# Group products of a CIN layer: whole float32 on halves of TensorE's rows, and a split sixth product in every second chunk

## The chip, the cores and the metric

One core of a Trainium2 chip runs the whole kernel. The metric is device time in microseconds, the median over several executions. TensorE (PE) multiplies into PSUM, VectorE (DVE) and ScalarE (ACT) work elementwise, GpSimd (POOL) and SyncE (SP) issue DMAs.

## What is computed

Two layers of a compressed interaction network on `x_emb` of 512 rows (b), 39 fields (i) and 16 embedding columns (d), with 128 outputs each:

```python
x = x_emb
outs = []
for W in (W0, W1):
    last = x.shape[1]
    inter = (x[:, :, None, :] * x_emb[:, None, :, :]).reshape(B, last * F, D)
    x = jnp.einsum('bid,hi->bhd', inter, W)
    outs.append(x.sum(axis=-1))
return jnp.concatenate(outs, axis=-1)
```

Of the second layer only the sum over d is needed, so it can be taken before W1: p[k, j, b] is the sum over d of x1[b, k, d] times x_emb[b, j, d], and the second output is W1 applied to p.

## The kernel before

The 512 x 16 columns (b, d) are done in 16 chunks (`CHUNKS`) of 512 (`CW`). Float32 matmuls are either whole (each two instructions on TensorE) or split: each operand is parted into a high part in the fp32r type and the rest as a low part, and three one-pass matmuls (high by high, high by low, low by high) take the place of one.

First layer, for chunk c:
- `product(c, s)` on VectorE (L508) multiplies pairs of fields, two tiles of 512 columns at a time. s = 0 and s = 1 write `z`, tiles 0 to 3, of which there is one buffer; s = 2 writes `z_whole`, tiles 4 and 5 (the fifth and sixth product), in two buffers.
- From chunk 3 on (`WHOLE_PAIRS`), s = 0 and 1 are split: `high(c, s)` on ScalarE (L382) copies `z` to `z_high`, and `low(c, s)` on VectorE (L513) subtracts it, to `z_low`.
- `pairs(c, s)` on TensorE multiplies with W0, six one-pass matmuls for each of s = 0 and 1 (L636 to L638) and two whole ones for s = 2 (L630). `squares(c)` (L652) adds the 36 squared fields, which are loaded three chunks at a time (`x_sq`, POOL), squared by ScalarE (`square`, L362 and L363), parted by VectorE (`low_squares`, L519) and put in place by DMAs of POOL (`place_squares`, L324).

Second layer, for chunk c: `x1_to_sbuf` on ScalarE (L388) copies the result, `turn_x1` on TensorE turns it by four transposes (L662), and ScalarE and VectorE part the turned result into `x1t_high` (L394) and `x1t_low` (L533). `group(c, g)` on TensorE then multiplies 128 of its rows (8 values of b by 16 of d) with `blocks`: a block-diagonal tile in which each b has its 16 rows of the fields (and a one, `FO` = 40 columns) in columns of its own, 320 in all. The blocks are split too: `split_xg` parts the loaded `xg_in` on ScalarE (L374) and VectorE (L528), and eight DMAs a chunk, four of SP (`fill_blocks`, L236) and four of POOL (L303), copy the parts to their places. The group is three matmuls (L675 to L677); `p_to_sbuf` on ScalarE (L399) copies it to `p`.

The order on each engine is written out by hand. TensorE's chunk c is `pairs(c, 0)`, four groups of chunk c-2, `pairs(c, 1)`, `turn_x1(c-1)`, `pairs(c, 2)`, `squares(c)`. In its turn c of the loop VectorE does `product(c+1, 0)`, `product(c+1, 2)`, `low(c+1, 0)`, `product(c+1, 1)`, `turned_to_low(c-1)`, `split_xg(c+1)`, in every third turn `low_squares`, and `low(c+1, 1)`. ScalarE does `x1_to_sbuf(c-1)`, two p copies, `high(c+1, 0)`, two p copies, `turned_to_high(c-1)`, `split_xg(c+1)`, `high(c+1, 1)`. A product waits until TensorE is done with the tile that it overwrites (`step_done`).

After the loop, the tail multiplies p with W1: 3 of 39 fields whole, 36 split in parts of four (`late_p_to_high` L433, `late_p_to_low` L565, `layer1_late` L695 to L697). The last two chunks' groups stand among them.

Of the kernel before, what the change touches and what calls it, by code (L numbers as in the profile page):

```python
# [22 lines left out]
GW = GROUP * FO  # L23
HALF = B // 2

# [51 lines left out]
def build(nc, x_rows, x_groups, x_first, x_squares, identity, w0, w1, out):  # L77
    ctx = ExitStack()
    with ctx:
# [19 lines left out]
        w0_whole = sb("w0_whole", [P, FULL - SPLIT, H])  # L99

# [27 lines left out]
        z_whole = sb("z_whole", [P, 2, FULL - SPLIT, CW])  # L128
        s_tile = sb("s_tile", [P, 2, CW], F32R)

        x1 = sb("x1", [P, CW])
        x1t_high = sb("x1t_high", [P, CW], F32R)
        x1t_low = sb("x1t_low", [P, CW], F32R)
        xg_in = sb("xg_in", [P, 2, GROUPS, F])

        xg = sb("xg", [P, 2, 2, GROUPS, FO], F32R)
        blocks = sb("blocks", [P, 2, GROUP, 2, GROUPS, FO], F32R)
# [4 lines left out]
        p_acc = [ps(f"p_acc{g}", [P, CW])[:, 0:GW] for g in range(GROUPS)]  # L142
# [15 lines left out]
        ones_ready = sem("ones_ready")  # L158
        first_loaded = [sem(f"first_loaded{n}") for n in range(WHOLE)]
        x_loaded = [sem(f"x_loaded{n}") for n in range(XS)]  # L160
        xg_first = [sem(f"xg_first{k}") for k in range(WHOLE)]
        xg_loaded = [sem(f"xg_loaded{k}") for k in range(2)]
        xg_high_done = sem("xg_high_done")
        xg_low_done = sem("xg_low_done")

        late_blocks_loaded = [sem(f"late_blocks_loaded{k}") for k in range(2)]
        blocks_loaded = [sem(f"blocks_loaded{k}") for k in range(2)]
# [7 lines left out]
        low_done = [sem(f"low_done{s}") for s in range(2)]  # L175
        step_done = [sem(f"step_done{s}") for s in range(4)]
        x1_out = sem("x1_out")
        x1_turned = sem("x1_turned")
        turned_high = sem("turned_high")
        turned_low = sem("turned_low")  # L180
# [32 lines left out]
        def _(sp):  # L213
# [10 lines left out]
            def fill_blocks(c):  # L224
                k = c % 2
                sp.wait_ge(xg_high_done, c + 1)
                sp.wait_ge(xg_low_done, c + 1)
                if c == 0:
                    sp.wait_ge(blocks_zero, 1)
                    sp.wait_ge(ones_ready, 2)  # L230
                if c >= 2:

                    sp.wait_ge(p_done, GROUPS * (c - 1))
# [14 lines left out]

            def load_xg(c):
                sp.dma_start(xg_in[:, c], x_groups[:, c * GROUPS:(c + 1) * GROUPS, :]).then_inc(xg_first[c], 16)  # L250
# [15 lines left out]
            load_xg(0)  # L266
            sp.dma_start(ident[:, :], identity[:, :]).then_inc(ident_loaded, 16)
            load_x(2)
            load_xg(1)
# [20 lines left out]
        def _(pool):  # L290
            def fill_blocks(c):
                k = c % 2
                pool.wait_ge(xg_high_done, c + 1)
                pool.wait_ge(xg_low_done, c + 1)
                if c == 0:
                    pool.wait_ge(blocks_zero, 1)
                    pool.wait_ge(ones_ready, 2)
                if c >= 2:

                    pool.wait_ge(p_done, GROUPS * (c - 1))  # L300
                for b in range(GROUP // 2, GROUP):
                    rows = slice(D * b, D * b + D)
                    pool.dma_start(blocks[rows, k, b].bitcast(F32), xg[rows, k].bitcast(F32))\  # L303
                        .then_inc(late_blocks_loaded[k], 16)

# [21 lines left out]
            def load_xg(c):  # L327
                pool.wait_ge(xg_low_done, c - 1)
                pool.dma_start(xg_in[:, c % 2], x_groups[:, c * GROUPS:(c + 1) * GROUPS, :])\
                    .then_inc(xg_loaded[c % 2], 16)  # L330

            pool.memset(sq_first[:, :, :], 0.0).then_inc(squares_zero, 1)
            pool.memset(xg[:, :, 0, :, F:FO].bitcast(F32), 1.0).then_inc(ones_ready, 1)
            pool.memset(xg[:, :, 1, :, F:FO].bitcast(F32), 0.0).then_inc(ones_ready, 1)
            pool.memset(blocks[:, :, :, :, :, :].bitcast(F32), 0.0).then_inc(blocks_zero, 1)
# [3 lines left out]
            fill_blocks(0)  # L339
            load_xg(2)  # L340
            place_squares(WHOLE)
            load_xg(3)
            fill_blocks(1)
            load_squares(1)
            for c in range(WHOLE, CHUNKS - 1):
                place_squares(c + 1)
                if c + 2 < CHUNKS:
                    load_xg(c + 2)
                fill_blocks(c)
                if c % PER_PIECE == 0 and c // PER_PIECE + 1 < PIECES:  # L350
                    load_squares(c // PER_PIECE + 1)
            fill_blocks(CHUNKS - 1)

        @block.scalar
        def _(act):
# [9 lines left out]
            def split_xg(c):  # L365
                k = c % 2
                if c < WHOLE:
                    act.wait_ge(xg_first[c], 16)
                else:
                    act.wait_ge(xg_loaded[k], 16 * (c // 2))  # L370
                if c >= 2:
                    act.wait_ge(blocks_loaded[k], 16 * GROUP // 2 * (c // 2))
                    act.wait_ge(late_blocks_loaded[k], 16 * GROUP // 2 * (c // 2))
                act.activation(xg[:, k, 0, :, 0:F], xg_in[:, k], ACT.Copy).then_inc(xg_high_done, 1)  # L374

# [7 lines left out]

            def x1_to_sbuf(c):
# [5 lines left out]
            def turned_to_high(c):  # L390
# [3 lines left out]
                act.activation(x1t_high[:, :], turned[:, :], ACT.Copy).then_inc(turned_high, 1)  # L394

            def p_to_sbuf(c, g):
                act.wait_ge(p_done, GROUPS * c + g + 1)
                at = c * GROUPS * GROUP + g * GROUP
                act.activation(p[:, :, at:at + GROUP], p_acc[g].rearrange("p (b j) -> p j b", b=GROUP),  # L399
                               ACT.Copy).then_inc(p_out, 1)  # L400
# [43 lines left out]
            split_xg(0)  # L444
            x1_to_sbuf(0)
            square(0)
            turned_to_high(0)
            split_xg(1)
            for c in range(2, CHUNKS):
                x1_to_sbuf(c - 1)  # L450
                if c == 2:
                    split_xg(2)
# [9 lines left out]
                turned_to_high(c - 1)  # L462
                if c + 1 < CHUNKS:
                    split_xg(c + 1)
# [12 lines left out]
            turned_to_high(CHUNKS - 1)  # L477
# [13 lines left out]
        def _(dve):  # L491
# [23 lines left out]

            def low_squares(piece):
# [4 lines left out]

            def split_xg(c):
                k = c % 2
                dve.wait_ge(xg_high_done, c + 1)
                if c >= 2:
                    dve.wait_ge(blocks_loaded[k], 16 * GROUP // 2 * (c // 2))
                    dve.wait_ge(late_blocks_loaded[k], 16 * GROUP // 2 * (c // 2))
                dve.tensor_tensor(xg[:, k, 1, :, 0:F], xg_in[:, k], xg[:, k, 0, :, 0:F].bitcast(F32), ALU.subtract)\  # L528
                    .then_inc(xg_low_done, 1)

            def turned_to_low(c):
                dve.wait_ge(turned_high, c + 1)
                dve.tensor_tensor(x1t_low[:, :], turned[:, :], x1t_high[:, :].bitcast(F32), ALU.subtract)\  # L533
                    .then_inc(turned_low, 1)
# [46 lines left out]
            split_xg(0)  # L581
# [4 lines left out]
            turned_to_low(0)  # L586
            split_xg(1)
# [3 lines left out]
            for c in range(2, CHUNKS):  # L591
                if c + 1 < CHUNKS:
                    product(c + 1, 0)
                    product(c + 1, 2)
                    if c == 2:
                        split_xg(2)
                    low(c + 1, 0)
                    product(c + 1, 1)
                else:
                    late_w1_to_low(0)  # L600
                turned_to_low(c - 1)
                if c + 1 < CHUNKS:
                    split_xg(c + 1)
# [7 lines left out]
            turned_to_low(CHUNKS - 1)  # L611
# [5 lines left out]
        def _(pe):  # L617
            def pairs(c, s):
# [4 lines left out]
                if c < WHOLE_PAIRS or s == 2:  # L623
# [3 lines left out]
                    for n, t in enumerate(tiles):  # L627
                        weights, moving = ((w0_whole[:, n, :], z_whole[:, c % 2, n, :]) if s == 2 else
                                           (w0_in[s][:, 0, n, :], (z_first if c == 1 and s == 0 else z)[:, t, :]))
                        mm = pe.matmul(acc, weights, moving, start=(t == 0), stop=False)  # L630
# [23 lines left out]
            def turn_x1(c):  # L654
                if c == 0:
                    pe.wait_ge(ident_loaded, 16)
                else:
                    pe.wait_ge(turned_low, c)
# [6 lines left out]
            def group(c, g):  # L665
                k = c % 2
                if g == 0:
                    pe.wait_ge(turned_low, c + 1)
# [118 lines left out]
```

## Time and profile before

| | |
|---|---|
| time, median of 3 (lowest to highest) | 157.53 us (157.35 to 157.56) |
| the profiled execution, its own time | 158.01 us |
| its span, first to last instruction | 156.2 us |
| granted clock of TensorE, mean | 1.000 |
| busy: PE, DVE, ACT, POOL | 151.2, 132.5, 99.8, 69.1 us |
| TensorE's weight loads, busy | 113.1 us |

The span is 1.81 us shorter than the execution's own time. Busy times are sums over the whole span; the records of matmuls overlap in part, so a long busy time of TensorE alone does not say that nothing holds it up. What an engine waits for is read from the rows in time.

### The profile page before, as it was taken

The numbers are of one execution on the slowest core, as the hardware profiler recorded it, in microseconds if no ns is written. First come the engines' busy times: TensorE is split into PE (matmuls) and PEld (weight loads), VectorE is DVE, ScalarE is ACT, GpSimd is POOL, SyncE is SP. The second block draws the span as 40 slices with busy tenths as digits, with TensorE's granted clock in tenths as the row PEclk, the third lists the DMA queues.
The fourth block names the chain that finished last, engine by engine and source line by source line (L and its number), as shares of the span: only waits on it lengthen the run. The fifth ranks groups of instructions, "written<-read, shape, count | busy, mean of one in ns | idle before, by whom it ended". The sixth has DMA issues, their size and how long they took to land.

```text
span 156.2 us, 2305 instructions
## 1 busy us (share of the span) xinstructions
PE 151.2 (97%) x752; PEld 113.1 (72%) x752; DVE 132.5 (85%) x141; ACT 99.8 (64%) x177; POOL 69.1 (44%) x133
## 2 busy tenths in 40 slices
PE   6999999999999999999999999999999999999993
PEld 3334447857686868778686868777686989999992
DVE  3397897979999999999999999999985989998600
ACT  3114627496656976767856679767689999984300
POOL 8510689861856647755637666195504000000000
PEclk9999999999999999999999999999999999999999
DMA  5999747999896959777697949774211001000100
GB/s 158 354 348 361 294 114 244 272 302 279 285 316 192 361 136 360 231 268 235 218 339 192 354 93 347 232 244 128 47 52 42 0 0 71 0 0 0 38 0 34
DMA packets 13003, 29.45 MB, mean 189 GB/s; under 512 B 4012, under 2 KB 8588, under 8 KB 11200
## 3 DMA queue, kind: packets, MB, share of 16 engines
q1 hardware_dynamic: 7856, 22.47, 43.2%
q0 software_dynamic: 5136, 6.85, 15.3%
q8 instruction: 6, 0.10, 0.3%
q14 instruction: 5, 0.04, 0.1%
HBM read 23.05 MB, written 0.52 MB: 151 GB/s over the span
## 4 chain that ended last, share of the span: by engine, by line
PE 74%; DMA 8%; ACT 6%; DVE 4%; POOL 2%; issue 2%; SPq 1%; ACTq 0%
PE x_acc L630 17%; PE x_acc L636 8%; PE x_acc L637 7%; PE x_acc L638 7%; PE p_acc L675 5%; PE p_acc L676 5%; PE p_acc L677 5%; DMA x_sq<-x_squares 4%; DMA x_in<-x_rows 4%; PE turned L662 3%; PE x_acc L697 3%; PE x_acc L696 3%; PE x_acc L695 3%; PE out_acc L695 2%; PE x_acc L652 2%
## 5 line engine op out<-in xcount | busy, mean ns | idle before, releaser
L382 ACT ACTIVATE z_high<-z 128x1024 fp32r<-128x1024 f32 x26 | 27.6, 1061 | 24.3 <-DVE z L508 24.3
L508 DVE TENSOR_TENSOR z<-x_in 128x1024 f32<-128x1024 f32 x31 | 37.8, 1220 | 4.2 <-DMA x_in<-x_rows 2.8
L303 POOL DMA_DIRECT2D blocks<-xg x64 | 31.2, 494 | 21.3 <-PE p_acc L677 16.7
L513 DVE TENSOR_TENSOR z_low<-z,z_high 128x1024 fp32r<-128x1024 f32 x26 | 31.8, 1225 | 4.6 <-ACT z_high L382 4.6
L630 PE MATMUL x_acc<-z_whole,w_whole 128*128 128x512 f32 x64 | 30.1, 593 | 0.0
L399 ACT ACTIVATE p<-p_acc 128x320 f32<-128x320 f32 x64 | 24.3, 436 | 3.0 <-PE p_acc L677 3.0
L324 POOL DMA_DIRECT2D s_tile<-sq_high x28 | 14.7, 528 | 22.9 <-DVE sq_low L519 14.0
L565 DVE TENSOR_TENSOR p_low<-p,late 128x1024 fp32r<-128x1024 f32 x18 | 21.0, 1221 | 1.0 <-ACT late L433 0.9
L636 PE MATMUL x_acc<-z_high,w_high 128*128 128x512 f32 x52 | 20.9, 402 | 0.3 <-DVE z_low L513 0.3
L675 PE MATMUL p_acc<-blocks,x1t_high 128*128 128x320 f32 x64 | 21.1, 330 | 0.0
L637 PE MATMUL x_acc<-z_low,w_high 128*128 128x512 f32 x52 | 20.4, 393 | 0.0
L638 PE MATMUL x_acc<-z_high,w_low 128*128 128x512 f32 x52 | 20.4, 392 | 0.0
L433 ACT ACTIVATE late<-p 128x1024 fp32r<-128x1024 f32 x18 | 18.2, 1101 | 3.1 <-PE x_acc L697 2.4
L676 PE MATMUL p_acc<-blocks,x1t_high 128*128 128x320 f32 x64 | 19.8, 310 | 0.0
L677 PE MATMUL p_acc<-blocks,x1t_low 128*128 128x320 f32 x64 | 19.8, 309 | 0.0
L508 DVE TENSOR_TENSOR z_whole<-x_in 128x1024 f32<-128x1024 f32 x16 | 19.5, 1219 | 0.0
L630 PEld LDWEIGHTS x_acc<-z_whole,w_whole 128*128 128x128 f32 x64 | 11.0, 190 | 8.1 <-issue 8.1
L675 PEld LDWEIGHTS p_acc<-blocks,x1t_high 128*128 128x128 f32 x64 | 12.0, 188 | 3.6 <-DVE x1t_low L533 3.4
L636 PEld LDWEIGHTS x_acc<-z_high,w_high 128*128 128x128 f32 x52 | 9.8, 188 | 5.7 <-issue 3.7
L676 PEld LDWEIGHTS p_acc<-blocks,x1t_high 128*128 128x128 f32 x64 | 12.1, 188 | 0.3 <-issue 0.2
L677 PEld LDWEIGHTS p_acc<-blocks,x1t_low 128*128 128x128 f32 x64 | 12.0, 188 | 0.0
L533 DVE TENSOR_TENSOR x1t_low<-turned,x1t_high 128x512 fp32r<-128x512 f32 x16 | 11.0, 685 | 1.1 <-ACT x1t_high L394 0.9
(65 smaller groups left out, 267.6 us busy)
## 6 DMA issues: line engine op xcount, KB each, us to landing
x_in<-x_rows SPq DMA_DIRECT2D x14, 1024.0 KB, 5.8
w_in<-w SPq DMA_DIRECT2D x13, 192.0 KB, 6.3
s_tile<-sq_high POOLq DMA_DIRECT2D x28, 72.0 KB, 4.4
x_in<-x_rows SPq DMA_DIRECT2D x2, 768.0 KB, 5.5
x_sq<-x_squares POOLq DMA_DIRECT2D x5, 256.0 KB, 6.2
blocks<-xg SPq DMA_DIRECT2D x64, 20.0 KB, 2.9
blocks<-xg POOLq DMA_DIRECT2D x64, 20.0 KB, 2.6
xg_in<-x_groups POOLq DMA_DIRECT2D x14, 78.0 KB, 4.9
```

Of the source, the lines that this page charges most:

```text
L303: pool.dma_start(blocks[rows, k, b].bitcast(F32), xg[rows, k].bitcast(F32))\
L382: act.activation(z_high[:, tiles, :], z[:, tiles, :], ACT.Copy).then_inc(high_done[s], 1)
L399: act.activation(p[:, :, at:at + GROUP], p_acc[g].rearrange("p (b j) -> p j b", b=GROUP), ACT.Copy).then_inc(p_out, 1)
L508: dve.tensor_tensor(to, second, first, ALU.mult).then_inc(product_done[s], 1)
L513: dve.tensor_tensor(z_low[:, tiles, :], z[:, tiles, :], z_high[:, tiles, :].bitcast(F32), ALU.subtract).then_inc(low_done[s], 1)
L630: mm = pe.matmul(acc, weights, moving, start=(t == 0), stop=False)
L636: pe.matmul(acc, w0_high[:, t, :], z_high[:, t, :], start=(t == 0), stop=False)
L637: pe.matmul(acc, w0_high[:, t, :], z_low[:, t, :], start=False, stop=False)
L638: mm = pe.matmul(acc, w0_low[:, t, :], z_high[:, t, :], start=False, stop=False)
L675: pe.matmul(p_acc[g], x1t_high[:, rows], x_high, start=True, stop=False)
L676: pe.matmul(p_acc[g], x1t_high[:, rows], x_low, start=False, stop=False)
L677: pe.matmul(p_acc[g], x1t_low[:, rows], x_high, start=False, stop=True).then_inc(p_done, 1)
```

## The change

- **Groups whole.** A group is no longer split. The turned result is copied whole (`turned_to_sbuf`, to `x1t`), and the blocks hold whole float32. The eight b of a group are parted into two halves of four: half n has rows 64n to 64n + 63, and its four b share the same 160 columns (`GW`) with the other half's. So a group is two whole matmuls of 64 rows by 160 columns, one on each half of TensorE's rows, into two banks of PSUM (`p_acc[pair + n]`); a bank holds that half of two groups. `groups(c, pair)` does two groups, and both banks are marked done with the second.
- **Blocks straight from memory.** `x_groups` has the column of ones in memory, so `split_xg`, `xg_in` and `xg` go, and with them work of ScalarE, VectorE and POOL. `fill_blocks(pair)` on SP loads the blocks of two chunks by eight DMAs from memory, in four slots.
- **Sixth product split in every second chunk** (3, 5, ..., 15). ScalarE copies the high part of tile 5 (`high_sixth`), VectorE subtracts (`low_sixth`), and TensorE does three one-pass matmuls in place of one whole one. The weights' parts are made once, in turn 2.

```diff
+        def split_sixth(c):
+            return c >= WHOLE_PAIRS and (c - WHOLE_PAIRS) % 2 == 0
...
-            def fill_blocks(c):
-                k = c % 2
-                sp.wait_ge(xg_high_done, c + 1)
-                sp.wait_ge(xg_low_done, c + 1)
...
-                for b in range(GROUP // 2):
-                    rows = slice(D * b, D * b + D)
-                    sp.dma_start(blocks[rows, k, b].bitcast(F32), xg[rows, k].bitcast(F32))\
-                        .then_inc(blocks_loaded[k], 16)
+            def fill_blocks(pair):
...
+                if pair >= 2:
+                    sp.wait_ge(p_done, GROUPS * 2 * (pair - 1))
+                first = pair % 2 * 2
+                at = slice(2 * pair * GROUPS, 2 * (pair + 1) * GROUPS)
+                for b in range(IN_HALF):
+                    for half in range(2):
+                        rows = slice(half * P // 2 + b * D, half * P // 2 + (b + 1) * D)
+                        sp.dma_start(blocks[rows, b, first:first + 2].rearrange("p k g j -> p (k g j)"),
+                                     x_groups[rows, at].rearrange("p g j -> p (g j)"))\
+                            .then_inc(blocks_loaded[pair % 2], 16)
...
             load_squares(0)
-            fill_blocks(0)
-            load_xg(2)
             place_squares(WHOLE)
-            load_xg(3)
-            fill_blocks(1)
             load_squares(1)
             for c in range(WHOLE, CHUNKS - 1):
                 place_squares(c + 1)
-                if c + 2 < CHUNKS:
-                    load_xg(c + 2)
-                fill_blocks(c)
...
+            def high_sixth(c):
+                act.wait_ge(product_done[2], c + 1)
+                act.wait_ge(step_done[2], c)
+                act.activation(sixth_high[:, :], z_whole[:, c % 2, 1, :], ACT.Copy).then_inc(sixth_high_done, 1)
...
+            def p_to_sbuf(c, n):
+                act.wait_ge(p_done, GROUPS * c + n + 1)
+                first, half = c * GROUPS * GROUP + n // 2 * 2 * GROUP, n % 2
+                to = p[:, :, first:first + 2 * GROUP].rearrange("p j (g r b) -> p j g r b", g=2, r=2)[:, :, :, half, :]
+                act.activation(to, p_acc[n].rearrange("p (g b j) -> p j g b", g=2, b=IN_HALF), ACT.Copy)\
+                    .then_inc(p_out, 1)
...
+            def low_sixth(c):
+                dve.wait_ge(sixth_high_done, (c - WHOLE_PAIRS) // 2 + 1)
+                dve.tensor_tensor(sixth_low[:, :], z_whole[:, c % 2, 1, :], sixth_high[:, :].bitcast(F32), ALU.subtract)\
+                    .then_inc(sixth_low_done, 1)
...
                     product(c + 1, 0)
+                    if split_sixth(c):
+                        low_sixth(c)
                     product(c + 1, 2)
...
+                    if s == 2 and split_sixth(c):
+                        pe.wait_ge(sixth_low_done, (c - WHOLE_PAIRS) // 2 + 1)
...
+                        pe.matmul(acc, w0_sixth_high[:, :], sixth_high[:, :], start=False, stop=False)
+                        pe.matmul(acc, w0_sixth_high[:, :], sixth_low[:, :], start=False, stop=False)
+                        mm = pe.matmul(acc, w0_sixth_low[:, :], sixth_high[:, :], start=False, stop=False)
...
-                pe.matmul(p_acc[g], x1t_high[:, rows], x_high, start=True, stop=False)
-                pe.matmul(p_acc[g], x1t_high[:, rows], x_low, start=False, stop=False)
-                pe.matmul(p_acc[g], x1t_low[:, rows], x_high, start=False, stop=True).then_inc(p_done, 1)
+            def groups(c, pair):
+                if pair == 0:
+                    pe.wait_ge(turned_out, c + 1)
+                    pe.wait_ge(blocks_loaded[c // 2 % 2], 16 * GROUP * (c // 4 + 1))
+                if c >= 1:
+                    pe.wait_ge(p_out, GROUPS * (c - 1) + pair + 2)
+                for g in (pair, pair + 1):
+                    at, acc_at = slice(g * P, (g + 1) * P), slice((g - pair) * GW, (g - pair + 1) * GW)
+                    for n in range(2):
+                        rows = slice(n * P // 2, (n + 1) * P // 2)
+                        mm = pe.matmul(p_acc[pair + n][:, acc_at], x1t[rows, at], blocks[rows, :, c % SLOTS, g, :],
+                                       start=True, stop=True)
+                        if g > pair:
+                            mm.then_inc(p_done, 1)
```

Three places in the order of instructions move. On VectorE, turn 5 of the loop, from the first pair's products to the second pair's subtraction, before:

```order
L508 TENSOR_TENSOR z<-x_in 128x1024
L508 TENSOR_TENSOR z_whole<-x_in 128x1024
L513 TENSOR_TENSOR z_low<-z,z_high 128x1024
L508 TENSOR_TENSOR z<-x_in 128x1024
L533 TENSOR_TENSOR x1t_low<-turned,x1t_high 128x512
L528 TENSOR_TENSOR xg<-xg_in,xg 128x4x39
L513 TENSOR_TENSOR z_low<-z,z_high 128x1024
```

and now:

```order
L475 TENSOR_TENSOR z<-x_in 128x1024
L485 TENSOR_TENSOR sixth_low<-z_whole,sixth_high 128x512
L475 TENSOR_TENSOR z_whole<-x_in 128x1024
L480 TENSOR_TENSOR z_low<-z,z_high 128x1024
L475 TENSOR_TENSOR z<-x_in 128x1024
L480 TENSOR_TENSOR z_low<-z,z_high 128x1024
```

Two subtractions ahead of the second `z_low` are gone, and one stands new ahead of `z_whole`, in every second turn.

On ScalarE, the same turn, before:

```order
L388 ACTIVATE x<-x_acc 128x512
L399 ACTIVATE p<-p_acc 128x40x8 x2
L382 ACTIVATE z_high<-z 128x1024
L399 ACTIVATE p<-p_acc 128x40x8 x2
L394 ACTIVATE x1t_high<-turned 128x512
L374 ACTIVATE xg<-xg_in 128x4x39
L382 ACTIVATE z_high<-z 128x1024
```

and now:

```order
L354 ACTIVATE x<-x_acc 128x512
L348 ACTIVATE sixth_high<-z_whole 128x512
L366 ACTIVATE p<-p_acc 128x40x2x4 x2
L343 ACTIVATE z_high<-z 128x1024
L366 ACTIVATE p<-p_acc 128x40x2x4 x2
L360 ACTIVATE x1t<-turned 128x512
L343 ACTIVATE z_high<-z 128x1024
```

The sixth product's copy stands ahead of the p copies and the first `z_high`; the copy of `xg` ahead of the second is gone.

On TensorE, the end of chunk 5, from the transposes to the next chunk's first pair, before:

```order
L662 MATMUL turned<-ident,x 128x128 x4
L630 MATMUL x_acc<-z_whole,w_whole 128x512 x2
L652 MATMUL x_acc<-s_tile,w_high 128x512
L636 MATMUL x_acc<-z_high,w_high 128x512
L637 MATMUL x_acc<-z_low,w_high 128x512
```

and now:

```order
L626 MATMUL turned<-ident,x 128x128 x4
L587 MATMUL x_acc<-z_whole,w_whole 128x512
L592 MATMUL x_acc<-sixth_high,w_sixth_high 128x512
L593 MATMUL x_acc<-sixth_low,w_sixth_high 128x512
L594 MATMUL x_acc<-sixth_high,w_sixth_low 128x512
L616 MATMUL x_acc<-s_tile,w_high 128x512
```

One of two whole matmuls has become three one-pass ones.

## Rows read from the trace of the kernel before

**Rows 1.** The page's first part: busy us (share of the span), instructions.

```profile
PE 151.2 (97%) x752; PEld 113.1 (72%) x752; DVE 132.5 (85%) x141; ACT 99.8 (64%) x177; POOL 69.1 (44%) x133
```

**Rows 2.** All waits of VectorE, 29 to 116 us: total, times, longest.

```profile
DVE z_low L513 <- ACT z_high L382: 3.5, 10, 0.8
```

**Rows 3.** Timeline of VectorE, one chunk: start, length, instruction [idle before].

```profile
63.47 1.22 DVE L508 TENSOR_TENSOR z<-x_in 128x1024 f32<-128x1024 f32 x1
64.61 0.68 DVE L533 TENSOR_TENSOR x1t_low<-turned,x1t_high 128x512 fp32r<-128x512 f32 x1
65.21 0.31 DVE L528 TENSOR_TENSOR xg<-xg_in,xg 128x156 fp32r<-128x156 f32 x1
65.82 1.23 DVE L513 TENSOR_TENSOR z_low<-z,z_high 128x1024 fp32r<-128x1024 f32 x1 [0.30 <-ACT z_high L382]
66.96 1.22 DVE L508 TENSOR_TENSOR z<-x_in 128x1024 f32<-128x1024 f32 x1
68.10 1.22 DVE L508 TENSOR_TENSOR z_whole<-x_in 128x1024 f32<-128x1024 f32 x1
69.31 1.22 DVE L513 TENSOR_TENSOR z_low<-z,z_high 128x1024 fp32r<-128x1024 f32 x1
70.45 1.22 DVE L508 TENSOR_TENSOR z<-x_in 128x1024 f32<-128x1024 f32 x1
```

**Rows 4.** Timeline of ScalarE, the same chunk.

```profile
64.73 1.06 ACT L382 ACTIVATE z_high<-z 128x1024 fp32r<-128x1024 f32 x1 [1.07 <-DVE z L508]
...
68.21 1.06 ACT L382 ACTIVATE z_high<-z 128x1024 fp32r<-128x1024 f32 x1 [1.25 <-DVE z L508]
```

**Rows 5.** Timeline of TensorE and its weight loads (PEld), the same chunk.

```profile
64.00 0.39 PE L636 MATMUL x_acc<-z_high,w_high 128*128 128x512 f32 x1
...
65.35 0.19 PEld L675 LDWEIGHTS p_acc<-blocks,x1t_high 128*128 128x128 f32 x1 [0.23 <-DVE x1t_low L533]
65.39 0.37 PE L675 MATMUL p_acc<-blocks,x1t_high 128*128 128x320 f32 x1
...
67.22 0.39 PE L636 MATMUL x_acc<-z_high,w_high 128*128 128x512 f32 x1
...
68.60 0.60 PE L662 MATMUL turned<-ident,x 128*128 128x128 f32 x4
69.04 1.88 PE L630 MATMUL x_acc<-z_whole,w_whole 128*128 128x512 f32 x4
...
71.00 0.40 PE L636 MATMUL x_acc<-z_high,w_high 128*128 128x512 f32 x1
```

**Rows 6.** Timeline of VectorE, a chunk with squares to part.

```profile
58.25 0.69 DVE L519 TENSOR_TENSOR sq_low<-sq,sq_high 128x512 fp32r<-128x512 f32 x1
```

**Rows 7.** Timelines of GpSimd, ScalarE and VectorE around chunk 3.

```profile
22.03 1.94 POOL L303 DMA_DIRECT2D blocks<-xg  x4
23.95 0.57 POOL L310 DMA_DIRECT2D x_sq<-x_squares  x1
...
29.69 1.23 DVE L513 TENSOR_TENSOR z_low<-z,z_high 128x1024 fp32r<-128x1024 f32 x1 [0.30 <-ACT z_high L382]
30.72 0.63 ACT L362 ACTIVATE sq<-x_sq 128x512 f32<-128x512 f32 x1 [1.07 <-DMA x_sq<-x_squares]
33.99 1.22 DVE L513 TENSOR_TENSOR z_low<-z,z_high 128x1024 fp32r<-128x1024 f32 x1 [0.81 <-ACT z_high L382]
```

**Rows 8.** Timelines of TensorE and ScalarE, the last whole pairs and the first groups.

```profile
20.28 3.60 PE L630 MATMUL x_acc<-z,landed 128*128 128x512 f32 x8
24.43 0.80 ACT L399 ACTIVATE p<-p_acc 128x320 f32<-128x320 f32 x2 [2.99 <-PE p_acc L677]
```

**Rows 9.** Timelines at the loop's end and in the tail, three engines.

```profile
115.09 1.23 DVE L513 TENSOR_TENSOR z_low<-z,z_high 128x1024 fp32r<-128x1024 f32 x1 [0.30 <-ACT z_high L382]
118.50 0.60 ACT L394 ACTIVATE x1t_high<-turned 128x512 fp32r<-128x512 f32 x1 [0.28 <-PE turned L662]
129.09 0.35 PE L695 MATMUL out_acc<-late 128*128 128x256 f32 x1 [0.51 <-DVE p_low L565]
```

More of the change, by code:

```diff
@@ L22 @@
 FO = F + 1
-GW = GROUP * FO
+IN_HALF = GROUP // 2
+GW = IN_HALF * FO
 HALF = B // 2
+SLOTS = 4
 ROWS = 4
@@ L128, in build @@
         z_whole = sb("z_whole", [P, 2, FULL - SPLIT, CW])
+        sixth_high = sb("sixth_high", [P, CW], F32R)
+        sixth_low = sb("sixth_low", [P, CW], F32R)
         s_tile = sb("s_tile", [P, 2, CW], F32R)
         x1 = sb("x1", [P, CW])
[L132 to L137, printed above, removed]
+        x1t = sb("x1t", [P, CW])
+        blocks = sb("blocks", [P, IN_HALF, SLOTS, GROUPS, FO])
         x2_sum = sb("x2_sum", [P, B])
@@ L141, in build @@
         turned = ps("turned", [P, CW])
-        p_acc = [ps(f"p_acc{g}", [P, CW])[:, 0:GW] for g in range(GROUPS)]
+        p_acc = [ps(f"p_acc{n}", [P, CW])[:, 0:2 * GW] for n in range(GROUPS)]
         out_acc = [ps("out_acc0", [P, CW])[:, 0:HALF], x1_acc[0][:, 0:HALF]]
@@ L157, in build @@
         blocks_zero = sem("blocks_zero")
-        ones_ready = sem("ones_ready")
         first_loaded = [sem(f"first_loaded{n}") for n in range(WHOLE)]
         x_loaded = [sem(f"x_loaded{n}") for n in range(XS)]
[L161 to L167, printed above, removed]
+        blocks_loaded = [sem(f"blocks_loaded{k}") for k in range(SLOTS // 2)]
         x_sq_loaded = sem("x_sq_loaded")
@@ L175, in build @@
         low_done = [sem(f"low_done{s}") for s in range(2)]
+        sixth_weights_high = sem("sixth_weights_high")
+        sixth_weights_low = sem("sixth_weights_low")
+        sixth_high_done = sem("sixth_high_done")
+        sixth_low_done = sem("sixth_low_done")
         step_done = [sem(f"step_done{s}") for s in range(4)]
@@ L290, in _ @@
         def _(pool):
[L291 to L304, printed above, removed]
             def load_squares(piece):
@@ L393, in turned_to_high @@
                     act.wait_ge(p_done, GROUPS * c)
[L394 to L400, printed above, removed]
+                act.activation(x1t[:, :], turned[:, :], ACT.Copy).then_inc(turned_out, 1)
+            def p_to_sbuf(c, n):
[4 more added lines that the diff above has]
+                    .then_inc(p_out, 1)
             def split_w0(part):
@@ L443, in _ @@
             split_w0(2)
-            split_xg(0)
             x1_to_sbuf(0)
             square(0)
-            turned_to_high(0)
-            split_xg(1)
+            turned_to_sbuf(0)
             for c in range(2, CHUNKS):
                 x1_to_sbuf(c - 1)
+                if split_sixth(c):
+                    high_sixth(c)
                 if c == 2:
-                    split_xg(2)
+                    act.wait_ge(w0_summed, 3)
+                    act.activation(w0_sixth_high[:, :], w0_whole[:, 1, :], ACT.Copy).then_inc(sixth_weights_high, 1)
                     act.wait_ge(weights_low, 4)
@@ L476, in _ @@
                 p_to_sbuf(CHUNKS - 2, g)
-            turned_to_high(CHUNKS - 1)
+            turned_to_sbuf(CHUNKS - 1)
             late_w1_to_high(2)
@@ L520, in low_squares @@
                     .then_inc(sq_low_done, 1)
[L522 to L534, printed above, removed]
             def sum_w0(part):
@@ L627, in pairs @@
                     for n, t in enumerate(tiles):
-                        weights, moving = ((w0_whole[:, n, :], z_whole[:, c % 2, n, :]) if s == 2 else
-                                           (w0_in[s][:, 0, n, :], (z_first if c == 1 and s == 0 else z)[:, t, :]))
-                        mm = pe.matmul(acc, weights, moving, start=(t == 0), stop=False)
+                        if t < FULL - 1 or not split_sixth(c):
+                            weights, moving = ((w0_whole[:, n, :], z_whole[:, c % 2, n, :]) if s == 2 else
+                                               (w0_in[s][:, 0, n, :], (z_first if c == 1 and s == 0 else z)[:, t, :]))
+                            mm = pe.matmul(acc, weights, moving, start=(t == 0), stop=False)
+                    if s == 2 and split_sixth(c):
+                        pe.wait_ge(sixth_low_done, (c - WHOLE_PAIRS) // 2 + 1)
+                        if c == WHOLE_PAIRS:
+                            pe.wait_ge(sixth_weights_low, 1)
+                        pe.matmul(acc, w0_sixth_high[:, :], sixth_high[:, :], start=False, stop=False)
+                        pe.matmul(acc, w0_sixth_high[:, :], sixth_low[:, :], start=False, stop=False)
+                        mm = pe.matmul(acc, w0_sixth_low[:, :], sixth_high[:, :], start=False, stop=False)
                 else:
@@ L663, in turn_x1 @@
                 mm.then_inc(x1_turned, 1)
[L665 to L668, printed above, removed]
-                    pe.wait_ge(blocks_loaded[k], 16 * GROUP // 2 * (c // 2 + 1))
-                    pe.wait_ge(late_blocks_loaded[k], 16 * GROUP // 2 * (c // 2 + 1))
-                if c >= 1:
-                    pe.wait_ge(p_out, GROUPS * (c - 1) + g + 1)
-                rows = slice(g * P, (g + 1) * P)
-                x_high, x_low = (blocks[:, k, :, n, g, :] for n in range(2))
-                pe.matmul(p_acc[g], x1t_high[:, rows], x_high, start=True, stop=False)
-                pe.matmul(p_acc[g], x1t_high[:, rows], x_low, start=False, stop=False)
-                pe.matmul(p_acc[g], x1t_low[:, rows], x_high, start=False, stop=True).then_inc(p_done, 1)
+            def groups(c, pair):
+                if pair == 0:
+                    pe.wait_ge(turned_out, c + 1)
+                    pe.wait_ge(blocks_loaded[c // 2 % 2], 16 * GROUP * (c // 4 + 1))
+                if c >= 1:
+                    pe.wait_ge(p_out, GROUPS * (c - 1) + pair + 2)
[7 more added lines that the diff above has]
+                            mm.then_inc(p_done, 1)
             def layer1(h):
@@ L715, in _ @@
                     pairs(c, 1)
-                for g in range(GROUPS):
-                    group(c - 2, g)
+                groups(c - 2, 0)
+                groups(c - 2, 2)
                 if c >= WHOLE_PAIRS:
@@ L722, in _ @@
                 squares(c)
-            for g in range(GROUPS):
-                group(CHUNKS - 2, g)
+            groups(CHUNKS - 2, 0)
+            groups(CHUNKS - 2, 2)
             layer1(0)
@@ L728, in _ @@
             layer1_late(1)
-            for g in range(GROUPS):
-                group(CHUNKS - 1, g)
+            groups(CHUNKS - 1, 0)
+            groups(CHUNKS - 1, 2)
             for part in range(2, LATE_HALF):
```

63 lines of the change are left out of this document (18 added, 45 removed).

## The prediction

> **What bounds the kernel now.** I read the page's first part, then the waits of VectorE, then the rows of one ordinary chunk in time. TensorE looks like the bound [rows 1]. But over the loop VectorE waits for ScalarE alone, never for TensorE [rows 2], and the rows of an ordinary chunk close a ring between VectorE and ScalarE [rows 3, 4]:
> - VectorE writes the second pair of products (63.47); ScalarE copies its high part (64.73 to 65.79); VectorE subtracts (65.82, after 0.30 of waiting).
> - 1.14 us on, VectorE writes the next chunk's first pair (66.96); while ScalarE copies that (68.21 to 69.27), VectorE writes the whole pair (68.10 to 69.32); it subtracts (69.31) and 1.14 us later is where it began (70.45).
>
> The ring takes 70.45 - 63.47 = 6.98 us. In it VectorE has one hole, under ScalarE's second copy; the subtraction of x1t_low and that of the xg parts lie in that hole, and the 0.30 is what they leave. The ring never waits for TensorE: the first pair of tiles is free when TensorE starts its groups (65.39), 1.57 us before VectorE writes them again (66.96) [rows 3, 5].
>
> TensorE's chunk also takes 71.00 - 64.00 = 7.00 us [rows 5]: first pair 1.39, groups 67.22 - 65.39 = 1.83, second pair 68.60 - 67.22 = 1.38, turn 0.44, whole pair and squares 1.96. It does not run freely: the first weight load of the groups waits 0.23 us for VectorE's x1t_low [rows 5]. So two things of nearly equal length run side by side, and the ring leads.
>
> A check over the loop: from one second-pair subtraction to the one 12 chunks on, 115.09 - 29.69 = 85.40 us [rows 7, 9]. Twelve rings are 83.76. One stall of 0.81 comes from ScalarE squaring late, since the x_sq load was late [rows 7]. The other 0.83 is the four chunks with a sq_low [rows 6], 0.21 each: there the hole holds three subtractions and overflows.
>
> **The change, part by part.** Durations are of the profiled execution, 158.01 us; the median is 157.53, and I take the difference to that.
>
> *VectorE loses x1t_low and the xg subtraction* (0.68 and 0.31, [rows 3]). Both lie in the hole, so an ordinary ring gains nothing: what it waits for is ScalarE's copy. In the four chunks with sq_low, that 0.69 us subtraction now fits the hole alone, which ScalarE holds open from 63.47 + 1.14 to 65.82, 1.21 us: 4 x 0.21 = **-0.83**.
>
> *ScalarE loses the xg copy, VectorE gains low_sixth, ScalarE high_sixth*, in chunks 3, 5, 7, 9, 11, 13, 15. low_sixth stands between the first pair's products and the whole pair's. That place has no hole: the whole pair's 1.21 us already fills the wait for ScalarE's first copy, to 0.01 us [rows 3, 4]. A 512-wide subtraction lets the next start after 65.21 - 64.61 = 0.60 us. The new order is 66.96 + 1.14 = 68.10 (low_sixth), 68.70 (whole pair), 69.84 (subtraction) against 69.31: +0.53 per ring. Six such chunks lie in the loop: 6 x 0.53 = **+3.18**. Its new wait, for high_sixth, holds up the whole pair's products behind it; but ScalarE does x1 and high_sixth, two half copies, right behind its second copy, so by 65.79 + 1.06 = 66.85, at twice that by 67.91, before 68.10. TensorE's new wait, for low_sixth (68.10 + 0.69 = 68.79), stands behind the fifth product, 69.04 + 0.86 = 69.90: no delay [rows 3 to 5]. high_sixth itself is half of a 1.06 us copy, between 0.53 and 1.06 us, and falls into 1.25 us of ScalarE's idle time [rows 4]: nothing in the loop. Were that cover gone, the first copy would be late by the excess, itself under low_sixth. In chunk 15 it delays ScalarE's copies ahead of the turned copy, which waits 0.28 us for TensorE now [rows 9]: 0.53 - 0.28 = 0.25 at most, 0 at least; the late p copies, their subtractions and TensorE's late matmuls, which already wait 0.51 us [rows 9], hang on it. I take the middle, **+0.12**.
>
> *The sixth product on TensorE*: a whole 512-column matmul is two instructions of 0.43, (1.96 - 0.23)/4 [rows 5]; three one-pass ones take 3 x 0.232 (1.39/6). -0.16 in split chunks, beside the ring: nothing. The sixth weights' high and low parts, one each, lie in ScalarE's wait before 24.43 and in the hole: nothing.
>
> *The groups on TensorE*: 12 matmuls of 320 columns (1.83) become 8 whole ones of 160 columns on half the rows, 16 instructions. No row shows half rows. One instruction costs 160/512 x 0.43 = 0.134: one after the other 2.15 per chunk, two at a time 1.09 with the starting half left out. The nearest row of small instructions with a load each is the turn, 0.44/4 = 0.11 each, so 1.76 [rows 5]; since a half has half of its rows to load, I take the middle of 1.09 and 1.76, **1.43**. TensorE's ordinary chunk is then 5.17 + 1.43 = 6.60 and a split one 6.44, against rings of 6.98 and 7.51: it waits, and what it saves ends there. The rule in "TensorEngine Tiling" (the Trainium skill, Key Properties) is that tiles on different rows load and multiply in parallel; by it the groups take 1.1 and the total would be 0.2 us lower; no row here shows it. "TensorE: Matmul & The Clock Gate" (the Trainium skill, LDWEIGHTS) speaks against the change: a load takes its columns at 1.2 GHz, about 107 ns for 128 however few rows, an estimate of 1.7 us for the 16 loads, and the total 0.15 us higher; the 0.11 of the turn agrees with it.
>
> *The head.* TensorE is dense up to the first groups (20.28 + 8 x 0.43 = 23.72), and ScalarE's first p copy came 0.71 later (24.43), after one group of 0.44 [rows 8]; the first high copy stands behind it. Now both copies wait for two groups, half of a chunk's groups: 0.55, 0.72 or 1.08 against 0.44, so +0.11 to +0.64; with 1.43, **+0.28**.
>
> *The loads.* Eight block loads per two chunks on SP replace eight copies there and eight on POOL, and no longer wait for splits. load_x is queued behind them, but x has three buffers, and VectorE waits for no x in the loop [rows 2]: nothing. On POOL the x_sq load loses an xg load and the four copies ahead of it; the copies alone are 1.94 [rows 7]. It lands before the second copy ends instead of 1.07 after it: **-0.81**. If it stays late, low_sixth of chunk 3 covers part, and 0.5 comes back at most.
>
> The sum: 0.28 + 3.18 - 0.81 - 0.83 + 0.12 = +1.94; 157.53 + 1.94 = 159.5 us. With the bounds of the groups, the tail and x_sq: 159.2 to 160.5.
>
> **The rivals.**
> - *The halves run one after the other.* Groups of 2.15 make TensorE's chunk 7.32, a split one 7.16, mean 7.24; the rings' mean is 7.25. TensorE then decides half of the chunks; the 1.57 us of slack evens most of it out. Head +0.64, some 0.3 of waits: 160.2. For it: no row shows halves at once.
> - *low_sixth costs the ring little* (the other side). If ScalarE's first copy came late for a reason of its own, such as the p copies waiting for groups that now end in pairs, the whole pair and low_sixth would both lie under it. It decides below 0.21 us per split chunk (6 x 0.32 = 1.94); at 0 the time is 156.3. Against it: that copy starts 0.03 us after its product, with 1.25 us idle ahead.
> - *TensorE was the bound*, and the ring only keeps its step. Then its mean, 6.52 against 7.00, brings 12 x 0.48, and two groups in the tail 0.8: 151.0. For it: its busy share [rows 1]; against: VectorE never waits for it [rows 2].
>
> **How the numbers follow.** Forecast 0.66, halves in turn 0.19, a free low_sixth 0.08, TensorE the bound 0.03, between the first and third 0.04. Within 0.2% (0.3 us, what a measurement of this kernel can tell from no change) lies only the last: 0.04. Faster 0.11, slower 0.85. The range 158.7 to 160.7 holds the forecast with its bounds and most of the first rival, and allows 0.5 us below for head and tail terms that cancel otherwise.
>
> **What would show it.** Right: VectorE's rings of 6.98 and 7.51 in turn, the chunks with sq_low no longer than others, TensorE waiting for z_low in the loop, x_sq landed before ScalarE wants it. Wrong: VectorE waiting for TensorE before a product (the first rival), rings of equal length (the second), or rings under 6.9 (the third).

## The result, and the profile after

The changed kernel takes 160.22 us (median of 4, 160.16 to 160.28) against 157.55 us before (157.35 to 157.82). The medians differ by 2.67 us, a quotient of 1.0169; the ratio computed over the runs is 1.0146 with a 95% interval of 1.0103 to 1.0189. The kernel is slower: the interval lies above 1, and the difference is under 2%. The forecast was 159.5 us, 158.7 to 160.7. The profiled execution took 160.23 us, its span 158.1 us.

The chain that ended last on the page of the kernel before; then, of the changed kernel, busy time and share of the span by engine and the same chain (answers to [rows 1]):

```profile
PE 74%; DMA 8%; ACT 6%; DVE 4%; POOL 2%; issue 2%; SPq 1%; ACTq 0%
...
PE 145.0 (92%) x823; PEld 103.2 (65%) x823; DVE 123.4 (78%) x117; ACT 99.1 (63%) x169; POOL 27.5 (17%) x53
...
DVE 42%; PE 25%; ACT 16%; issue 10%; DMA 4%; SPq 1%; ACTq 0%
```

TensorE is busy 6.2 us less, VectorE 9.1 us, GpSimd 41.6 us, and the kernel is slower. The chain ran through TensorE for 74% of the span and now runs through VectorE for 42%. Before the change, two bounds were nearly equal, and the page's chain followed TensorE; that the ring of VectorE and ScalarE set the pace there too is shown by the experiments, not by this line.

All waits of VectorE in the loop of the changed kernel, 29 to 118 us (total, times, longest; answers to [rows 2]):

```profile
DVE z_low L480 <- ACT z_high L343: 12.0, 13, 1.1
```

VectorE waits for ScalarE alone, as before, but 12.0 us in place of 3.5: what left the hole left it empty. Two rings in the timeline of VectorE (start, length, instruction, idle before; answers to [rows 3] and [rows 6]):

```profile
45.62 1.22 DVE L475 TENSOR_TENSOR z<-x_in 128x1024 f32<-128x1024 f32 x1
46.76 0.69 DVE L485 TENSOR_TENSOR sixth_low<-z_whole,sixth_high 128x512 fp32r<-128x512 f32 x1
47.36 1.22 DVE L475 TENSOR_TENSOR z_whole<-x_in 128x1024 f32<-128x1024 f32 x1
48.49 1.22 DVE L480 TENSOR_TENSOR z_low<-z,z_high 128x1024 fp32r<-128x1024 f32 x1
49.63 1.22 DVE L475 TENSOR_TENSOR z<-x_in 128x1024 f32<-128x1024 f32 x1
51.98 1.23 DVE L480 TENSOR_TENSOR z_low<-z,z_high 128x1024 fp32r<-128x1024 f32 x1 [1.12 <-ACT z_high L343]
53.12 1.22 DVE L475 TENSOR_TENSOR z<-x_in 128x1024 f32<-128x1024 f32 x1
54.25 1.22 DVE L475 TENSOR_TENSOR z_whole<-x_in 128x1024 f32<-128x1024 f32 x1
55.46 1.23 DVE L480 TENSOR_TENSOR z_low<-z,z_high 128x1024 fp32r<-128x1024 f32 x1
56.61 1.22 DVE L475 TENSOR_TENSOR z<-x_in 128x1024 f32<-128x1024 f32 x1
57.74 0.69 DVE L491 TENSOR_TENSOR sq_low<-sq,sq_high 128x512 fp32r<-128x512 f32 x1
58.95 1.23 DVE L480 TENSOR_TENSOR z_low<-z,z_high 128x1024 fp32r<-128x1024 f32 x1 [0.52 <-ACT z_high L343]
60.09 1.22 DVE L475 TENSOR_TENSOR z<-x_in 128x1024 f32<-128x1024 f32 x1
```

With `sixth_low` the ring is 53.12 - 45.62 = 7.50 us, without it 60.09 - 53.12 = 6.97. In the first, `sixth_low` pushes `z_whole` back by 0.61 us (it starts 1.74 after the ring's first product, against 1.13) and the subtraction behind it by 0.53 (2.87 against 2.34). In the second, `sq_low` lies in the hole and leaves 0.52 of it: the chunks with a `sq_low` are now as long as the others.

TensorE in the same kernel, one set of groups and what follows, matmuls and weight loads (answers to [rows 5]):

```profile
36.95 1.36 PE L640 MATMUL p_acc<-blocks,x1t 64*128 64x160 f32 x16
38.78 0.50 PE L600 MATMUL x_acc<-z_high,w_high 128*128 128x512 f32 x1 [0.48 <-DVE z_low L480]
...
36.94 1.12 PEld L640 LDWEIGHTS p_acc<-blocks,x1t 64*128 64x128 f32 x16 [0.36 <-issue]
```

Sixteen instructions, each of which would take 0.134 us alone by the prediction's estimate, 2.15 us in all, lie within 1.36 us, the last one's record included: the halves run two at a time. Then TensorE waits for VectorE's subtraction; what it saved ends in that wait.

The head and the ends of the loop, on TensorE, ScalarE, GpSimd and VectorE (answers to [rows 7] to [rows 9]):

```profile
20.33 3.60 PE L587 MATMUL x_acc<-z,landed 128*128 128x512 f32 x8
24.78 0.77 ACT L366 ACTIVATE p<-p_acc 128x320 f32<-128x320 f32 x2 [3.46 <-PE p_acc L640]
29.88 0.61 ACT L334 ACTIVATE sq<-x_sq 128x512 f32<-128x512 f32 x1
...
21.46 0.55 POOL L297 DMA_DIRECT2D x_sq<-x_squares  x1
...
30.01 1.23 DVE L480 TENSOR_TENSOR z_low<-z,z_high 128x1024 fp32r<-128x1024 f32 x1 [0.92 <-ACT z_high L343]
116.83 1.23 DVE L480 TENSOR_TENSOR z_low<-z,z_high 128x1024 fp32r<-128x1024 f32 x1 [1.12 <-ACT z_high L343]
```

The first p copy comes 24.78 - 20.33 = 4.45 us after TensorE's last dense stretch begins, against 4.15 before [rows 8]: +0.30. The x_sq load is issued at 21.46 instead of 23.95, and ScalarE squares at 29.88 without waiting. The loop takes 116.83 - 30.01 = 86.82 us against 85.40.

### The profile page after: what moved, and what is told of

The parts are those of the page before. It is cut to its first block, busy times and chain, and to the rows that moved or that the text cites. A ratio compares the mean times of both kernels' runs of the same rounds, so it can differ in the third digit from the quotient of the medians.

```text
span 158.1 us, 2264 instructions
## 1 busy us (share of the span) xinstructions
PE 145.0 (92%) x823; PEld 103.2 (65%) x823; DVE 123.4 (78%) x117; ACT 99.1 (63%) x169; POOL 27.5 (17%) x53
## 4 chain that ended last, share of the span: by engine, by line
DVE 42%; PE 25%; ACT 16%; issue 10%; DMA 4%; SPq 1%; ACTq 0%
DVE z L475 19%; DVE z_low L480 10%; ACT z_high L343 9%; DVE z_whole L475 9%; PE x_acc L587 8%; DMA x_in<-x_rows 4%; PE x_acc L663 3%; PE x_acc L662 3%; PE x_acc L661 3%; ACT late L389 3%; DVE sixth_low L485 2%; PE out_acc L661 2%; PE out_acc L662 2%; PE out_acc L663 2%; ACT p L366 2%
## 5 line engine op out<-in xcount | busy, mean ns | idle before, releaser
L587 PE MATMUL x_acc<-z_whole,w_whole 128*128 128x512 f32 x50 | 24.1, 593 | 0.0
L640 PEld LDWEIGHTS p_acc<-blocks,x1t 64*128 64x128 f32 x256 | 17.9, 186 | 5.9 <-issue 5.8
L640 PE MATMUL p_acc<-blocks,x1t 64*128 64x160 f32 x256 | 21.7, 309 | 0.0
L661 PE MATMUL out_acc<-late 128*128 128x256 f32 x36 | 10.3, 287 | 1.4 <-DVE p_low L523 1.4
L354 ACT ACTIVATE x<-x_acc 128x512 f32<-128x512 f32 x16 | 9.3, 584 | 3.5 <-PE x_acc L616 3.5
L587 PEld LDWEIGHTS x_acc<-z_whole,w_whole 128*128 128x128 f32 x50 | 8.3, 191 | 4.8 <-issue 4.8
L602 PEld LDWEIGHTS x_acc<-z_high,w_low 128*128 128x128 f32 x52 | 9.8, 188 | 2.3
L601 PEld LDWEIGHTS x_acc<-z_low,w_high 128*128 128x128 f32 x52 | 9.8, 188 | 1.4
L661 PE MATMUL x_acc<-late 128*128 128x256 f32 x36 | 10.4, 288 | 0.0
L662 PE MATMUL x_acc<-p_low,late 128*128 128x256 f32 x36 | 10.2, 283 | 0.0
```

What stands on the lines that cost most here:

```text
L601: pe.matmul(acc, w0_high[:, t, :], z_low[:, t, :], start=False, stop=False)
L602: mm = pe.matmul(acc, w0_low[:, t, :], z_high[:, t, :], start=False, stop=False)
L640: mm = pe.matmul(p_acc[pair + n][:, acc_at], x1t[rows, at], blocks[rows, :, c % SLOTS, g, :], start=True, stop=True)
L661: pe.matmul(out_acc[h], w_high, high, start=False, stop=False)
```

## The experiments

Two theories were set against each other: the ring of VectorE and ScalarE sets the loop's pace, or TensorE does. Dots stand for lines left out. In the first four, the kernel before took 157.86 us (157.51 to 158.05) on their chip; in the last two 157.84 (157.34 to 158.47).

### The sixth product whole again

```diff
         def split_sixth(c):
-            return c >= WHOLE_PAIRS and (c - WHOLE_PAIRS) % 2 == 0
+            return False
```

(The parts of the sixth weights and the `low_sixth` of the tail go with it.)

> The changed kernel with the sixth product whole in all chunks (no high_sixth, no low_sixth, no split of its weights); groups and block loads as changed. Ring theory (VectorE and ScalarE set the loop, low_sixth lies on the ring): every ring 6.98 us, the six of 7.50 gone, so 6 x 0.52 = 3.1 us less than the changed kernel and 0.1 less in the tail: 157.0 us, about the time of the kernel before. TensorE theory (TensorE sets the loop): each of seven chunks gets its 0.16 us back, 1.1 us more than the changed kernel: 161.3 us.

Measured: 157.01 us, ratio 0.9947 to the kernel before (0.9926 to 0.9968). Two second-pair subtractions of VectorE in its timeline:

```profile
44.07 1.23 DVE L478 TENSOR_TENSOR z_low<-z,z_high 128x1024 fp32r<-128x1024 f32 x1 [1.12 <-ACT z_high L343]
...
51.05 1.23 DVE L478 TENSOR_TENSOR z_low<-z,z_high 128x1024 fp32r<-128x1024 f32 x1 [1.13 <-ACT z_high L343]
```

All rings are 6.98 us. TensorE has more to do than in the changed kernel, and the time is 160.22 - 157.01 = 3.2 us less (the spans, 158.1 and 154.9, differ by as much): that is what the split of the sixth product costs there. The rest of the change gains 157.86 - 157.01 = 0.9 us. It shortens TensorE's groups in every chunk, and the rings stay as they were: TensorE did not set the pace before.

### The same split, in the hole

```diff
                 x1_to_sbuf(c - 1)
-                if split_sixth(c):
-                    high_sixth(c)
...
                     high(c + 1, 0)
+                    if split_sixth(c + 1):
+                        high_sixth(c + 1)
...
                     product(c + 1, 0)
-                    if split_sixth(c):
-                        low_sixth(c)
                     product(c + 1, 2)
                     low(c + 1, 0)
                     product(c + 1, 1)
...
+                    if split_sixth(c + 1):
+                        low_sixth(c + 1)
                 else:
-                    low_sixth(c)
                     late_w1_to_low(0)
```

> The changed kernel with the sixth product still split in the same seven chunks, but done one turn earlier: high_sixth of the next chunk right behind ScalarE's first z_high copy, low_sixth between the second pair's products and their subtraction, where VectorE waits 1.13 us for ScalarE. The same work on every engine, at another place. Ring theory: the 0.60 us fits the hole, all rings 6.98, 157.0 us as without the split. Work theory (what costs is VectorE's amount of work): no change against the changed kernel, 160.2 us.

Measured: 157.03 us, ratio 0.9952 (0.9935 to 0.9968). One turn of VectorE, with both `sixth_low` and `sq_low`:

```profile
51.10 1.23 DVE L480 TENSOR_TENSOR z_low<-z,z_high 128x1024 fp32r<-128x1024 f32 x1 [1.13 <-ACT z_high L343]
...
55.73 1.22 DVE L475 TENSOR_TENSOR z<-x_in 128x1024 f32<-128x1024 f32 x1
56.87 0.68 DVE L485 TENSOR_TENSOR sixth_low<-z_whole,sixth_high 128x512 fp32r<-128x512 f32 x1
57.47 0.68 DVE L491 TENSOR_TENSOR sq_low<-sq,sq_high 128x512 fp32r<-128x512 f32 x1
58.08 1.23 DVE L480 TENSOR_TENSOR z_low<-z,z_high 128x1024 fp32r<-128x1024 f32 x1
```

The same seven subtractions cost nothing here: 58.08 - 51.10 = 6.98 us, even with `sq_low` beside them. So it is the place in the ring that costs 3.2 us, not the work. Against the first experiment, TensorE has less to do in seven chunks, and the time is the same, 157.03 and 157.01.

### The split of the sixth product alone

The edit is the sixth product's part of the change, put into the kernel before; one place of it:

```diff
                     product(c + 1, 0)
+                    if split_sixth(c):
+                        low_sixth(c)
                     product(c + 1, 2)
```

> The kernel before with only the sixth product's split, placed as in the change; groups split and blocks copied as before. Ring theory: six rings 0.53 longer and up to 0.25 in the tail, the chunks with sq_low still 0.21 longer and the late x_sq stall partly under low_sixth: 157.5 + 2.9 = 160.4 us, 159.9 to 160.9. TensorE theory: seven chunks 0.16 shorter, 156.4 us.

Measured: 162.36 us (161.97 to 164.06), ratio 1.0309 (1.0252 to 1.0366): slower as the ring theory has it, but 2 us above its figure and outside its range. The profiled execution (162.51 us, span 160.4) shows where. First the loop's start, the ring of a split chunk and the loop's end on VectorE, then ScalarE and TensorE in the tail:

```profile
30.01 1.22 DVE L533 TENSOR_TENSOR z_low<-z,z_high 128x1024 fp32r<-128x1024 f32 x1
...
45.17 1.23 DVE L533 TENSOR_TENSOR z_low<-z,z_high 128x1024 fp32r<-128x1024 f32 x1 [0.30 <-ACT z_high L393]
...
52.66 1.23 DVE L533 TENSOR_TENSOR z_low<-z,z_high 128x1024 fp32r<-128x1024 f32 x1 [0.30 <-ACT z_high L393]
...
118.16 1.23 DVE L533 TENSOR_TENSOR z_low<-z,z_high 128x1024 fp32r<-128x1024 f32 x1 [0.30 <-ACT z_high L393]
118.86 1.49 ACT L438 ACTIVATE late<-w_in 128x1536 fp32r<-128x1536 f32 x1 [0.73 <-DMA w_in<-w]
...
124.40 0.42 PE L715 MATMUL p_acc<-blocks,x1t_high 128*128 128x320 f32 x1 [1.01 <-DVE x1t_low L558]
```

The ring is 52.66 - 45.17 = 7.49 us, as in the changed kernel, and the loop, 118.16 - 30.01 = 88.15 us, is 2.75 longer than before, near what the ring theory makes it. About half of what I had not counted lies in the tail, 160.4 - 118.16 = 42.2 us from the last second-pair subtraction to the span's end, 1.1 more than before; it waits for the last load of W1 (0.73) and, on TensorE, for x1t_low, which stands behind the tail's low_sixth and W1 subtraction (1.01). In the changed kernel neither wait occurs. The other half is three pieces of 0.3 to 0.4: the loop begins at 30.01 instead of 29.69, the time outside the span is 2.1 us instead of 1.8, and the kernel before takes 157.86 here, where I had taken 157.5.

### Another order, groups as changed

```diff
                 pairs(c, 0)
-                if c < WHOLE_PAIRS:
-                    pairs(c, 1)
+                pairs(c, 1)
                 groups(c - 2, 0)
                 groups(c - 2, 2)
-                if c >= WHOLE_PAIRS:
-                    pairs(c, 1)
...
                     product(c + 1, 0)
-                    if split_sixth(c):
-                        low_sixth(c)
+                    product(c + 1, 1)
+                    low(c + 1, 0)
+                    low(c + 1, 1)
                     product(c + 1, 2)
-                    low(c + 1, 0)
-                    product(c + 1, 1)
...
-                if c + 1 < CHUNKS:
-                    low(c + 1, 1)
```

The edit is against the changed kernel. ScalarE does both `high` copies ahead of the p copies; the sixth product is whole.

> The first experiment's kernel (groups as changed, sixth whole) with the ring broken by another order: TensorE does both split pairs of a chunk before its groups; VectorE does product first pair, product second pair, subtraction first, subtraction second, whole pair, so that each wait for a ScalarE copy is filled with the other pair's work; ScalarE does both z_high copies before the four p copies. Ring theory: VectorE's five long instructions take 5 x 1.14 and 0.1 more, 5.8 us, and TensorE's chunk becomes the bound: pairs 2.77, groups 1.2 to 1.3, turn 0.44, whole pair and squares 1.96, together 6.4 to 6.5 against 6.98: 12 x 0.5 = 6 us less than the first experiment, 151 us, between 150 and 152.5. If the loop's pace is set by something else (ScalarE, loads), the time stays at 156 to 157.

Measured: 151.66 us, ratio 0.9605 (0.9581 to 0.9629). All waits of VectorE from 29 to 105 us (total, times, longest):

```profile
DVE z L470 <- PE x_acc L589: 4.7, 8, 1.0
```

TensorE's last split matmul ahead of the groups, the first two instructions of the groups (a window that ends at 63.9), all sixteen, and two turns in the timeline of the same kernel:

```profile
63.35 0.39 PE L589 MATMUL x_acc<-z_high,w_low 128*128 128x512 f32 x1
63.67 0.41 PE L627 MATMUL p_acc<-blocks,x1t 64*128 64x160 f32 x2
...
63.67 1.36 PE L627 MATMUL p_acc<-blocks,x1t 64*128 64x160 f32 x16
64.96 0.65 PE L613 MATMUL turned<-ident,x 128*128 128x128 f32 x4
...
71.55 0.66 PE L613 MATMUL turned<-ident,x 128*128 128x128 f32 x4
```

Now VectorE waits for TensorE and no longer for ScalarE, and from 29 to 105 us TensorE's matmuls wait for no other engine, here and in the next two experiments: the ring is broken, TensorE is the bound, at 71.55 - 64.96 = 6.59 us a chunk, 0.1 above what I had reckoned. The first two instructions of the groups, one on each half, lie within 0.41 us, where one record alone is 0.40.

### The whole change in that order

```diff
                     if split_sixth(c):
                         low_sixth(c)
+                    product(c + 1, 1)
+                    low(c + 1, 0)
+                    low(c + 1, 1)
                     product(c + 1, 2)
-                    low(c + 1, 0)
-                    product(c + 1, 1)
```

The edit is against the changed kernel; the orders of ScalarE and TensorE are those of the fourth experiment.

> The whole change (groups whole on halves, sixth product split in every second chunk) with the order of the fourth experiment; low_sixth directly behind the first pair's products, where VectorE waits for TensorE there. With TensorE the bound, the split now takes its 0.16 us off seven chunks: 151.7 - 1.0 = 150.7 us, 150 to 151.2. If low_sixth costs its 0.60 us even here, 151.7 + 3 = 154.7 us.

Measured: 150.28 us, ratio 0.9528 (0.9495 to 0.9561): the fastest of all. The turns on TensorE, around a split and an ordinary chunk:

```profile
57.75 0.65 PE L622 MATMUL turned<-ident,x 128*128 128x128 f32 x4
64.13 0.66 PE L622 MATMUL turned<-ident,x 128*128 128x128 f32 x4
70.69 0.65 PE L622 MATMUL turned<-ident,x 128*128 128x128 f32 x4
```

A split chunk takes 6.38 us, a whole one 6.56. Here the split pays: 151.66 - 150.28 = 1.4 us, of which seven chunks make 7 x 0.18 = 1.3.

### That order alone

The kernel before with the same order of pairs, products, subtractions and copies.

> The kernel before with the order of the fourth experiment alone: groups split in three matmuls, blocks copied, sixth whole. Ring theory: VectorE's turn falls to 5.8 + 0.6 + 0.25 = 6.65 us, but TensorE's chunk is 2.77 + 1.80 + 0.44 + 1.96 = 6.97 and becomes the bound at nearly the old pace; what is left to gain is the chunks with sq_low (0.2 each) and part of the x_sq stall: 156 to 157.5 us, against 157.7 before. So the order alone brings little and the groups alone (first experiment) bring little, together they bring 6 us. If the order alone brings more than 3 us, the groups are not what the fourth experiment gained from.

Measured: 156.95 us (156.47 to 158.07), ratio 0.9951 (0.9928 to 0.9974). Two turns on TensorE:

```profile
67.16 0.60 PE L660 MATMUL turned<-ident,x 128*128 128x128 f32 x4
74.07 0.60 PE L660 MATMUL turned<-ident,x 128*128 128x128 f32 x4
```

A chunk takes 6.91 us: TensorE with split groups is nearly as long as the ring of 6.98. So the order alone gains 0.9 us, the groups alone 0.9 us, both 6.2 us: each takes away one of two bounds of almost equal length.

## Why the prediction held, and where it was off

- **The bound.** That the ring leads and TensorE follows was the base of everything, and it is shown: more work on TensorE cost nothing (sixth whole, against the split in the hole), the same work on VectorE at another place cost nothing (in the hole), and breaking the ring gained 157.01 - 151.66 = 5.35 us on top of the first experiment. One reading was off: the 0.23 us that the first weight load of the groups waits did not hold TensorE up by that much, as the matmul behind it starts 65.39 - 65.16 = 0.23 after the one ahead, the usual step. Freed of the ring, TensorE's old chunk is 6.91 us, 0.09 under the 7.00 read beside it.
- **low_sixth, +3.18.** Six rings of 7.50 instead of 6.97, 6 x 0.53. Undoing it gave 3.2 us with the tail.
- **The stall and the squares, -0.81 and -0.83.** The loop is 86.82 - 85.40 = 1.42 us longer, forecast 3.18 - 1.64 = 1.54. Neither stall nor overflow is left in the rows.
- **The groups, 1.43 a chunk.** The size held by luck; what it was put together from did not. The value was the middle of two halves at a time (1.09) and the turn's rate (1.76). In the fourth experiment, the stretch from the end of the last split matmul to the transposes is 64.96 - 63.35 - 0.23 = 1.38 us. In it the halves run two at a time: the single starts in the trace come in pairs, 0.136 us from pair to pair, 8 x 0.136 = 1.09. The other 0.29 lies at the ends: 0.09 ahead of the first pair, 0.10 more from the first pair to the second, and 0.10 ahead of the transposes. The first transpose then takes 0.05 longer than in the kernel with split groups, 1.43 in all. So TensorE's chunks of 6.59 and 6.38 us agree with the forecast's 6.60 and 6.44, where the prediction had no such cost at the ends. Loads of halves come in pairs too, 16 within 1.12 us. The estimate of 1.7 us from the rule on LDWEIGHTS (107 ns each, "TensorE: Matmul & The Clock Gate" in the Trainium skill) added them up one after another, which these rows do not show. The rule of "TensorEngine Tiling" (the Trainium skill, Key Properties), that tiles load and multiply in parallel, agrees with the rows. On the loop's time the groups had little effect, as TensorE waits either way.
- **The rival of halves in turn.** Its figure, 160.2, is the time that was measured, so the time alone could not tell it from the forecast. The rows do: the halves do not run in turn, and VectorE never waits for TensorE in the loop, which was that rival's sign.
- **The head, +0.28.** +0.30 from the dense stretch to the first p copy, the term's own quantity; it holds the 0.09 ahead of the first pair and the 0.10 behind it. That stretch began 0.05 later; in the six experiments it began at 20.44 to 20.70, against 20.28 before, which no run explains.
- **The tail, +0.12.** From the last second-pair subtraction to the span's end: 158.1 - 116.83 = 41.3 us, before 156.2 - 115.09 = 41.1. VectorE's first subtraction of a late p stands 7.22 us behind that mark, against 7.09 before and 7.09 in the first experiment, where the sixth product is whole: 0.13.
- **Left out: the time outside the span, and a low base.** The span rose from 156.2 to 158.1, 1.9 us, where the sum said 1.94. But the measured time lies 2.1 us above the span, and 1.8 before. The sum took that difference as fixed. It is 1.8 in the reordered kernel before, and 1.9 to 2.2 in each kernel that has the new groups or the split sixth product; what makes it was not tried and stays open. The rest of the way to the median's +2.67 is that the profiled execution before, 158.01 us, lay above its median, 157.53; in the later rounds the kernel before had medians of 157.86 and 157.84, so that the base of the sum was low by 0.3.

The forecast's centre is thus 0.7 us low, by these two and not by a term of the loop.

## What to carry to other kernels

An engine that is busy 97% of the span need not be the bound: look for a chain between the other engines that closes on itself without ever waiting for it, and add up its length. Work taken out of a hole in such a ring gains nothing, and a small piece put at a place without a hole costs nearly its full length every time (0.53 of 0.60 us here). Read where the holes are, not only how busy the engine is. The page's chain of work can follow either of two bounds that are nearly equal. Where two bounds are nearly equal, removing one shows almost nothing, and the change is judged only after the other is gone too.

## What the runs showed of the hardware

Whole float32 matmuls on 64 rows each, with different rows and different banks, run two at a time: in the fourth experiment 16 instructions of 160 columns start in pairs, 0.136 us from pair to pair, within 1.36 us with the last record, and their weight loads lie within 1.12 us. By its columns one alone would take 0.134 us, an estimate from 0.43 us for 512 columns. A set costs some 0.3 us more than its 8 x 0.136 = 1.09: 0.09 ahead of it, 0.10 behind the first pair, 0.10 ahead of the transposes and 0.05 in the first of these. "TensorEngine Tiling" (the Trainium skill, Key Properties) says that changing the tiling mode drains TensorE. The extra time at both ends of a set fits two changes a chunk; no run here leaves the changes out, so the cause is not shown.
